# Three accumulators in turn instead of four in a graph layer on one core, with a reordered first round

## The edit

There are three accumulators (NA = 3), and the eight tiles of a round take them in turn: 0, 1, 2, 0, 1, 2, 0, 1. Semaphores of the scatters are now one for each place of a tile in its round; a scatter waits for the last earlier one into the same accumulator. The zeros are written over three accumulators, in 30 pieces, the graph block loads three for each chunk, and its two additions are now both of 512 numbers a partition. In round 0 alone, the sums of the first group are made ahead of the transposes of the node rows, and the addition of rows comes after the first group's targets.

```diff
@@ -45,7 +45,7 @@
 LAST = (80, 2)
 FULL = (RE, GT)
 SPARE = 150
-NA = 4
+NA = 3
 G4 = 4 * D
 GC = G4 // 128
 IFG = 6
@@ -307,7 +307,7 @@
             hm = sb("hm", [128, KD, C], F32, st)
 
             gathered = [sem(f"gathered{g}") for g in range(2)]
-            scattered = [[sem(f"scattered{a}_{g}") for g in range(2)] for a in range(NA)]
+            scattered = [[sem(f"scattered{j}_{g}") for g in range(2)] for j in range(GT)]
             cast, dst_turned = sem("cast"), sem("dst_turned")
             equal_ready, target_ready = sem("equal_ready"), sem("target_ready")
             summed, sums_copied = sem("summed"), sem("sums_copied")
@@ -356,18 +356,24 @@
                 pool.wait_ge(sums_copied, 2 * (2 * h + g) + T // 2)
                 pool.sem_inc(pool_turn)
                 for j in range(T):
-                    a = j
-                    if not due(h) and not g:
-                        pool.wait_ge(zero_out[a], 16 * (ZS + (a == NA - 1)))
-                    if g:
-                        pool.wait_ge(scattered[a][0], 16 * (h + 1))
-                    elif due(16 * h):
-                        pool.wait_ge(scattered[a][1], 16 * h)
+                    place = GT * g + j
+                    a = place % NA
+                    if place >= NA:
+                        before = place - NA
+                        pool.wait_ge(scattered[before % GT][before // GT], 16 * (h + 1))
+                    else:
+                        if not due(h):
+                            pool.wait_ge(zero_out[a], 16 * (ZS + (a == NA - 1)))
+                        before = 2 * GT - 1
+                        while before % NA != a:
+                            before -= 1
+                        if due(16 * h):
+                            pool.wait_ge(scattered[before % GT][before // GT], 16 * h)
                     pool.sem_inc(pool_turn)
                     pool.indirect_dma_start(
                         out=acc_d[a], out_offset=bass.IndirectOffsetOnAxis(ap=target[0:P, g, j:j + 1], axis=0),
                         in_=sums[0:P, g, j, :], in_offset=None, compute_op=ALU.add,
-                    ).then_inc(scattered[a][g], 16)
+                    ).then_inc(scattered[j][g], 16)
 
             def turn_targets(pe, h, g, of=FULL):
                 P, T = of
@@ -393,9 +399,9 @@
             def copy_sums(act, h, g, of=FULL):
                 P, T = of
                 act.wait_ge(summed, 2 * h + g + 1)
-                for a in range(NA):
+                for j in range(GT):
                     if due(16 * h):
-                        act.wait_ge(scattered[a][g], 16 * h)
+                        act.wait_ge(scattered[j][g], 16 * h)
                 for m in range(T // 2):
                     nc.scalar.activation(sums[0:P, g, 2 * m:2 * m + 2, :], prod[m][0:P], ACT.Copy)\
                       .then_inc(sums_copied, 1)
@@ -433,9 +439,9 @@
 
                 step(nc.vector.scalar_tensor_tensor(out=move[0:P, 0:T], in0=dstf[0:P, g, 0:T], scalar=spare[0:P],
                                                     in1=dup[0:P, 0:T], op0=ALU.subtract, op1=ALU.mult))
-                for a in range(NA):
+                for j in range(GT):
                     if due(16 * h):
-                        dve.wait_ge(scattered[a][g], 16 * h)
+                        dve.wait_ge(scattered[j][g], 16 * h)
                 nc.vector.tensor_tensor(target[0:P, g, 0:T], dstf[0:P, g, 0:T], move[0:P, 0:T], ALU.subtract)\
                   .then_inc(target_ready, 1)
                 assert done[0] == EDGE_LINKS
@@ -578,6 +584,8 @@
                 def body(i):
                     turn_targets(pe, i, 0)
                     if not due(i):
+                        sum_equal(pe, i, 0)
+                        turn_rows(pe, i)
                         pe.wait_ge(mixw_in, 16 * MIX_LOADS)
                     pe.wait_ge(xk_ready, i + 1)
                     if due(i):
@@ -588,7 +596,8 @@
                                                 start=k == 0, stop=k == KD - 1)
                     last.then_inc(kv_made, 1)
                     turn_targets(pe, i, 1)
-                    sum_equal(pe, i, 0)
+                    if due(i):
+                        sum_equal(pe, i, 0)
                     pe.wait_ge(kvn_ready, i + 1)
                     if due(i):
                         pe.wait_ge(kv_added, i)
@@ -603,7 +612,6 @@
                     if unit_of(i) is not None:
                         turn_weights(pe, unit_of(i))
 
-                turn_rows(pe, 0)
                 weights_apart(pe, H2, body)
 
             @block.scalar
@@ -625,9 +633,13 @@
                 act.dma_start(wraw[:], W_hh.rearrange("(c p) d -> p c d", p=128)).then_inc(w_in, 16)
 
                 def body(i):
+                    if not due(i):
+                        copy_sums(act, i, 0)
+                        copy_rows(act, i)
                     act.wait_ge(cen_ready, i + 1)
                     nc.scalar.activation(sq[:], cen[:], ACT.Square).then_inc(sq_ready, 1)
-                    copy_sums(act, i, 0)
+                    if due(i):
+                        copy_sums(act, i, 0)
                     act.wait_ge(gvar_ready, i + 1)
                     nc.scalar.activation(groot[:], gvar[:], ACT.Sqrt).then_inc(groot_ready, 1)
                     copy_sums(act, i, 1)
@@ -638,7 +650,6 @@
                     if isinstance(i, int) and i == WU + 1:
                         load_biases(act)
 
-                copy_rows(act, 0)
                 weights_apart(act, H2, body)
 
             @block.vector
@@ -650,7 +661,6 @@
                 nc.vector.tensor_copy(spare[:], spare_i[:]).then_inc(spare1, 1)
                 dve.wait_ge(spare1, 1)
                 links = 5 + REFINE_STEPS
-                add_rows(dve, 0)
 
                 def body(i):
                     done = [0]
@@ -672,6 +682,7 @@
                     cast_targets(dve, i, 1)
                     find_equal(dve, i, 0)
                     if not due(i):
+                        add_rows(dve, i)
                         dve.wait_ge(mixw_in, 16 * MIX_LOADS)
                     dve.wait_ge(kv_made, i + 1)
                     nc.vector.tensor_tensor(kv[:], bank[3][0:R, :].rearrange("p (s c) -> p s c", c=HC),
@@ -758,9 +769,9 @@
                 gather_group(pool, HL, 1, of=LAST)
                 scatter_group(pool, HL, 0)
                 scatter_group(pool, HL, 1, LAST)
-                for a in range(NA):
-                    pool.wait_ge(scattered[a][0], 16 * (HL + 1))
-                    pool.wait_ge(scattered[a][1], 16 * (HL + (a < LAST[1])))
+                for j in range(GT):
+                    pool.wait_ge(scattered[j][0], 16 * (HL + 1))
+                    pool.wait_ge(scattered[j][1], 16 * (HL + (j < LAST[1])))
 
             @block.tensor
             def _(pe):
@@ -925,9 +936,9 @@
                     dve.wait_ge(ht_in[b], 32 * NA * (n + 1))
                     if due(2 * n):
                         dve.wait_ge(h_turned, 2 * n)
-                    nc.vector.tensor_tensor(ht[:, b, 0:2], ht[:, b, 0:2], ht[:, b, 2:4], ALU.add).then_inc(pair_ready, 1)
+                    nc.vector.tensor_tensor(ht[:, b, 0], ht[:, b, 0], ht[:, b, 1], ALU.add).then_inc(pair_ready, 1)
                     dve.wait_ge(pair_ready, c + 1)
-                    nc.vector.tensor_tensor(hsum[:, b], ht[:, b, 0], ht[:, b, 1], ALU.add).then_inc(hsum_ready, 1)
+                    nc.vector.tensor_tensor(hsum[:, b], ht[:, b, 0], ht[:, b, 2], ALU.add).then_inc(hsum_ready, 1)
 
                 def statistics(c):
                     for m in range(KD):
```

## What the kernel has to compute

```python
def gnn(node_feats, src, dst, eps, W1, b1, W2, b2, gamma, beta):
    neigh = segment_sum(node_feats[src], dst, num_segments=n)     # 100,000 edges, 6,250 nodes
    h = (1.0 + eps) * node_feats + neigh
    h = relu(h @ W1 + b1) @ W2 + b2
    ...                                                           # batch norm

xn = layernorm(x)
x = x + gnn(xn, src, dst, ...) + mix(xn, ...)
x = x + lstm_part(layernorm(x), ...)
```

## Where the time went without the edit

| what | before |
|---|---|
| time, median of 3 (lowest to highest) | 16080.13 us (16075.95 to 16086.33) |
| profiled execution: its time, its span | 16096.5 us, 16094.8 us |
| POOL busy | 2040.0 us, all of it in the first 2663 us |
| DVE, ACT, PE busy | 10109.2, 5158.2, 12549.7 us |
| 0 to 420 us: DMA share, rate | 0.68, 166 GB/s |
| 1200 to 2700 us: DMA share, rate | 0.52 to 0.53, 83 to 87 GB/s |
| 3500 to 4000 us (LSTM): DMA share | 0.02 |

### Its profile

How to read it: one execution, slowest core, us unless ns; L and a number is a source line. 1 busy time by engine, 2 the same in 40 slices (tenths; PEclk the granted TensorE clock), 3 DMA queues, 4 the chain that set the end, 5 groups by cost and what they waited for, 6 DMA issues and landing times. The chain is left out here.

```text
span 16094.8 us, 920575 instructions
## 1 busy us (share of the span) xinstructions
PE 12549.7 (78%) x375284; PEld 11596.3 (72%) x375284; DVE 10109.2 (63%) x84155; ACT 5158.2 (32%) x32368; POOL 2040.0 (13%) x1573
## 2 busy tenths in 40 slices
PE   3444446888888888888888888888888888888887
PEld 2333334788888888888888888888888888888886
DVE  4443222666666666666666666666666666666667
ACT  1111111333333333333333333333333333333333
POOL 5887885000000000000000000000000000000000
PEclk8666777555555555555555555555555555555556
DMA  6555554100000000000000000000000000000000
GB/s 169 90 91 84 83 83 99 67 2 2 2 2 2 2 2 2 2 2 2 2 2 2 2 2 2 2 2 2 2 2 2 2 2 2 2 2 2 2 2 17
DMA packets 622798, 340.12 MB, mean 21 GB/s; under 512 B 455829, under 2 KB 571433, under 8 KB 622134
## 3 DMA queue, kind: packets, MB, share of 16 engines
q0 software_dynamic: 150048, 204.90, 7.9%
q1 hardware_dynamic: 461968, 129.69, 3.9%
q10 hardware_dynamic: 10742, 5.06, 0.1%
HBM read 172.29 MB, written 160.65 MB: 21 GB/s over the span
## 5 line engine op out<-in xcount | busy, mean ns | idle before, releaser
L1363 PE MATMUL bank<-hrest,whh 128*128 128x1 bf16 (+1 forms) x300000 | 9080.9, 166 | 1920.2 <-DVE hrest L1487 1920.2
L1363 PEld LDWEIGHTS bank<-hrest,whh 128*128 128x128 bf16 x300000 | 8555.7, 104 | 2483.1 <-DVE hrest L1487 2482.7
L1431 ACT ACTIVATE gates<-bank 128x4 f32<-128x4 f32 x12500 | 2198.1, 176 | 8137.1 <-DVE bank L1468 7260.1
L1468 DVE TENSOR_REDUCE bank<-bank 128x4 f32<-128x12 f32 x12500 | 2212.9, 177 | 3178.9 <-PE bank L1363 2296.2
L1363 PE MATMUL bank<-xsteps,wih 128*128 128x15 bf16 (+1 forms) x60048 | 2715.4, 174 | 0.0
L1476 DVE CUSTOM_DVE_ANT_1 uv<-gates 128x4 f32<-128x4 f32 x12500 | 2041.6, 163 | 445.9
L1363 PEld LDWEIGHTS bank<-xsteps,wih 128*128 128x128 bf16 x60048 | 2278.7, 103 | 0.0
L1439 ACT ACTIVATE bank<-gates 128x1 f32<-128x1 f32 x12500 | 2188.1, 175 | 119.3
L1492 DVE TENSOR_TENSOR hrest<-hrest 128x1 f32<-128x1 f32 x12500 | 1993.3, 159 | 216.2
L1497 DVE TENSOR_TENSOR hrest<-hrest 128x1 f32<-128x1 f32 x12500 | 1981.5, 159 | 217.3
L1363 PE MATMUL bank<-ones,gbias 128*128 128x5 bf16 x10008 | 1679.9, 168 | 9.7 <-DMA xsteps<-x_d 9.7
(11 more groups left out here) (167 smaller groups left out, 3295.4 us busy)
## 6 DMA issues: line engine op xcount, KB each, us to landing
acc_d<-zero SPq DMA_DIRECT2D x40, 640.0 KB, 12.6
ht<-acc_d SPq DMA_DIRECT2D x100, 224.0 KB
xsteps<-x_d SPq DMA_DIRECT2D x1252, 15.0 KB, 1.7
U<-hrest SPq DMA_DIRECT2D x1250, 5.0 KB, 1.7
x_d<-x SPq DMA_DIRECT2D x25, 750.0 KB, 3.2
rows<-xn_d,staged_i POOLq DMA_INDIRECT x782
acc_d<-sums,target POOLq DMA_INDIRECT x782, 3.8
xi<-xn_d SPq DMA_DIRECT2D x50, 125.0 KB
```

Of the source, the lines that this page charges most:

```text
L1363: return nc.tensor.matmul(to, w, v, start=start, stop=True, skip_group_check=True)
L1431: nc.scalar.activation(gates[:, k, 0:2 * NG_[k]:2], zi[k], ACT.Tanh).then_inc(ifg_act[k], 1)
L1468: nc.vector.tensor_reduce(zi[k], gi[k][b][:, s], axis=AX.X, op=ALU.add).then_inc(ifg_summed[k], 1)
```

## On the chip

About level: a run takes 0.19% less time than it did.

| what | before | after |
|---|---|---|
| time, median (lowest to highest), 17 runs each | 16075.33 us (16069.98 to 16086.33) | 16043.83 us (16036.51 to 16057.56) |
| profiled execution: its time, its span | 16096.5, 16094.8 us | 16049.07, 16047.3 us |
| POOL busy | 2040.0 us | 2040.4 us |
| first block of rounds opens | 120.0 us | 109.0 us |
| first scatter | 145.5 us | 123.8 us |

The changed kernel is faster by 31.5 us of medians: ratio 0.9981, interval 0.9973 to 0.9988. Each profile is of one execution; that of the kernel before ran 21 us over the median of its runs, that of the changed kernel 5 us. The two differ by 47.5 us: 15.4 at the last scatter, 22.8 in the graph block, 0.4 in the normalisation, 10.3 in the LSTM, less 1.4 behind it. The experiments show whether the LSTM's part is the change's.

The account below looks back on a forecast made before the run. The prediction took the untouched LSTM to fill most of the span, with the change acting in the first 2900 us. Start 19 plus graph block 12 minus late landings 3 gave 28 us less: 16052 us, range 16033 to 16078.

Parts of the forecast that it names:

- The start, forecast at 19 us: Before the edges: ten fewer zero pieces save up to 13.7 us of issuing; first scatter near 126 us, 19 us sooner.
- everything behind it follows: After the first scatter: all keeps its 19 us gain, as GpSimd issues without gaps to the end of the edges.
- What opens the block of rounds: End of the zeroing: the block still waits for the last stores of normalised rows, estimated at 113 us.
- The rounds, forecast at 3 us of late landings: Edge scatters: reuse after 5.6 us against a 3.85 us landing keeps GpSimd's pace; 3 us added in all for late landings.
- the 1.7 us that the prediction took: Edge scatters: time left between a landing 3.85 us after its start and the accumulator's reuse after 5.6 us.
- The rival: Edge scatters: close additions into one accumulator land past 6 us, costing 120 us; about 16170 us, slower: chance 0.07.
- The graph block, forecast at 12 us: Sum of accumulators: a quarter less to load and a first addition half as long make it 12 us shorter.
- most of the remaining 13.3 us of waits: Graph block: of 25.4 us waiting for loads, 12.1 precede the first chunk; most of the other 13.3 us should end.

Follow-up runs that it names:

- run 15: Not a run: in "the scatters run 15 to 17 us earlier" the word is a verb, and the number begins a time.

## Review

### Why the total came out right, with its parts mis-sized

**The total.** The prediction was 28 us less, 16052 us in a range of 16033 to 16078. Measured were 31.5 us less, 16043.83 us, an interval of 19 to 43 us less. That is 0.19%, just inside the 0.2% within which the prediction saw a chance of 0.48, and the interval reaches to both sides of it. Two things make up the gain. Thirty pieces of zeros instead of forty are written ahead of the edges, so that the scatters run 15 to 17 us earlier; and the block of the graph convolution is shorter by 19 to 23 us, because TensorE no longer waits for the sums of the accumulators.

**The start, forecast at 19 us.** The first scatter came 21.7 us sooner, but only 15.4 us reached the last one. The step that failed is "everything behind it follows": GpSimd idled 2.8 us ahead of the fourth scatter and 4.2 us ahead of the second group, whose sums were not ready. The fourth scatter adds into the accumulator of the first, and that early addition landed late: the fourth started 8.2 us after the first, where the prediction took 3.85 us for a landing. What lasts is the zeros'. The second group began at 158.3, 158.1 and 159.5 us in three kernels with 40 pieces of zeros, at 139.6 to 143.1 us in four with 30: means of 158.6 and 141.8, so 17 us. The rounds open only 13 us earlier in these means (121.7 and 108.8 us); what gives the other 4 us was not tested. With the 40 pieces put back alone, the last scatter was at 2659.5 us, against 2646.7 us changed and 2662.1 us before. The reorder of the first round gives nothing that can be seen: undone alone, the second group began at 141.7 us, inside the others' spread, and made alone in the kernel before, at 159.5 against 158.3 us. It advances the first group by 5 to 8 us, and then the second group's own chain sets the pace: in the changed kernel TensorE first waits 9.4 us for the normalised keys and values, and only behind them, at 137.9 us, begins the second group's sums.

**What opens the block of rounds**, in which the edges are walked. The prediction put it at 113 us, by the landing of the last stores of normalised rows. It opened at 109.0 us, half a microsecond behind SyncE's last issue; so it did in the kernel before (120.0 us) and in four variants, with 20 pieces of zeros at 89.6 us. There the queue's issuing is the bound, slowed to 1.34 to 1.70 us a piece of zeros while the DMA engines were full. In two variants with 30 pieces, the ones with the wide addition and with the fourth load, the stores did come last: SyncE waited 1.2 and 0.8 us for them, and the rounds opened 1.6 and 1.2 us behind its last issue, at 107.5 and 110.2 us. So the stores landed there at about 107 and 110 us, 3 to 6 us sooner than the prediction put them, and about a microsecond behind the end of the issuing.

**The rounds, forecast at 3 us of late landings.** They cost nothing that can be seen. From the second group's start to the last scatter all seven kernels with three or four accumulators (the two compared and five variants) took 2501 to 2504 us. The mechanism was right: a scatter has landed 3.85 us after its start, and three issues take 5.6 us. The margin is smaller than the 1.7 us that the prediction took, though. With two accumulators, a scatter that waited for one of them started 4.63 us after it, not 3.85 us, so about 1 us is left of the margin with three. The Trainium skill, page "DMA: Bandwidth & Descriptors", section "Anatomy of one DMA — SWDGE (gpsimd) path", says that most of a DMA's fixed time of about 2 us is the receipt of the write, which must come before the semaphore moves. The trace agrees as far as it can show it: the issue takes 1.57 us of the 3.85, and 2.3 us pass behind it; what part of them is the receipt, no run here shows.

**The rival**, additions into one accumulator that land ever later, did not come about. Even at two accumulators the median landing stayed 3.8 us. Single additions did land later, up to 7.8 us after their start with three accumulators and 7.9 us with two, but up to 6.3 us also with four and the reordered first round, where each tile of a group has its own, so the closer reuse is not needed for it. With two accumulators the waits came from the closer reuse and cost 175 us over 196 groups, and the kernel took 16202.3 us in its one run, against 16094.9 us of the kernel before on the same chip.

**The graph block, forecast at 12 us.** It measured 22.8 us, the largest error and the main part of the profile's gain. The mis-sized term is "most of the remaining 13.3 us of waits": the prediction counted VectorE's waits for its loads. These went nearly as forecast, from 25.4 to 13.1 us in all, though the first of them did not shorten (12.1 and 12.9 us). But what bounds the block is TensorE, which turns each summed chunk and multiplies it by the weights, and it was idle for 24.4 us of the 212 us from its first transpose on, where it is idle for 8.1 of 191 us now. It waited in the chunks whose loads had long landed, too, since VectorE runs the statistics of one chunk, then the two additions of another, and the first of 1.23 us made that chain longer than TensorE's work. With the wide addition alone put back the block took 212.0 us, with a fourth load alone 212.9 us, with neither 202.8 us. TensorE's pitch shows both terms apart: 7.20 us a chunk now; 7.5 to 7.7 us in nearly every chunk with the wide addition; 7.25 us and mostly 7.5 to 8.2 us in turn with the fourth load; 7.66 us and mostly 8.2 to 9.2 us in turn before.

**How far the total was luck.** The errors, 4 us too much at the start, 3 us taken off for late landings that cost nothing and 11 us too little in the graph block, cancelled only in part: by the profiles these stages gained 38 us, not 28. That the timed 31.5 us came so close to 28 is partly luck.

**The LSTM** took 10.3 us less in the profile of the changed kernel. That is not the change's: the kernel before with nothing but its first round reordered took 12891.5 us there, and the changed kernel and four variants of it with three accumulators 12887.3 to 12896.6 us; the 12904.4 us of the kernel before is the one profile that stands out. So the trace's gain up to the first LSTM step, 38.6 us, is the one to set beside the timed 31.5 us. It lies inside the interval; the 7 us between them were not settled, though the profiled execution of the kernel before, 21 us over its median, may hold part of them: in another profile of the same graph block, that of the kernel before with the reordered first round, the block took 223.2 us and not 225.6.

### What to carry to other kernels

To size the end of a wait, look at the engine that bounds the stage (here TensorE, idle for 24.4 us), not only at the waits of the engine that feeds it (13.3 us behind the first): a shorter operation in the feeder's chain also pays in the chunks where the feeder waited for nothing. The idle time is no exact measure either: 8.1 us of it stayed, and the rest of the gain was busy time and an earlier first transpose. The time from one chunk to the next, 7.66 to 9.2 us before and 7.20 us after, tells it most plainly. A gain read at the first item of a pipeline is to be read again at the second and at the last, since the next item's own chain may take it back. And rotating buffers of an accumulating DMA need a reuse distance longer than what the issuer sees, wait included, not only longer than the landing.

### What the runs showed of the hardware

- A scatter of 128 rows of 1 KB that adds in memory had a median landing of 3.8 us, whether two, three or four accumulators took turns; single ones took up to 6.3 us with four, 7.8 us with three and 7.9 us with two. With two accumulators, a scatter that waited for another mostly started 4.5 to 4.8 us after it, 0.8 us behind its landing.
- With the DMA engines full (DMA share 0.90 to 0.98), SyncE issued the last run of zero pieces, 640 KB each, in 1.34 to 1.70 us a piece. In six of eight kernels the next block opened 0.45 to 0.5 us after its last issue, so transfers that nobody in that block waits for still held back its end; in the other two it waited for the landing of its stores, 1.2 and 0.8 us.
- From one profile to the next of nearly equal kernels, the LSTM took 12887 to 12904 us, a spread of 0.13% that is half of the effect studied here.
